# A four-layer GNN on one core: roots, a bias and powers regrouped in the first edge stage, and two stages reordered

**Trace summary.** How to read it: one execution, slowest core, us unless ns; L and a number is a source line. 1 busy time by engine, 2 the same in 40 slices (tenths; PEclk the granted TensorE clock), 3 DMA queues, 4 the chain that set the end, 5 groups by cost and what they waited for, 6 DMA issues and landing times. The chain is left out here.

```text
span 4801.0 us, 61755 instructions
## 1 busy us (share of the span) xinstructions
PE 3689.9 (77%) x15177; PEld 2297.4 (48%) x15177; DVE 3394.1 (71%) x10418; ACT 2215.8 (46%) x4450; POOL 3256.1 (68%) x2850
## 2 busy tenths in 40 slices
PE   5677777738887566649887999999698848687975
PEld 3455555625444455524443555555344447565322
DVE  7887777834555577745553888888776759787964
ACT  1466666612333466523325777777322222222742
POOL 1477878756788466657772888888678766552557
PEclk9898988968999777779999999999899979899988
DMA  3344444432333355534442333333333348685863
GB/s 90 104 124 118 123 117 123 120 85 69 86 88 86 112 178 171 177 101 133 125 129 78 123 127 125 130 126 120 107 103 107 99 143 249 165 187 134 279 199 115
DMA packets 463594, 621.22 MB, mean 129 GB/s; under 512 B 71541, under 2 KB 220204, under 8 KB 463308
## 3 DMA queue, kind: packets, MB, share of 16 engines
q1 hardware_dynamic: 402700, 534.09, 36.0%
q0 software_dynamic: 54912, 83.37, 7.7%
q10 hardware_dynamic: 5696, 0.55, 0.1%
HBM read 402.95 MB, written 218.46 MB: 129 GB/s over the span
## 5 line engine op out<-in xcount | busy, mean ns | idle before, releaser
L1180 PE MATMUL ps<-big,Whh 128*128 128x512 f32 x1176 | 540.0, 595 | 34.2 <-DVE big L1198 30.8
L697 PE MATMUL ps<-W2b,hid 128*128 128x128 f32 x1568 | 245.0, 322 | 198.1 <-DVE rN L882 138.9
L1603 PE MATMUL ps<-big,We 128*128 128x512 f32 x800 | 373.3, 622 | 2.6 <-DVE big L1753 1.6
L1753 DVE SCALAR_TENSOR_TENSOR big<-r2N,zN 128x512 f32<-128x512 f32 x400 | 253.2, 687 | 149.4 <-issue 92.5
L697 PEld LDWEIGHTS ps<-W2b,hid 128*128 128x128 f32 x1568 | 232.2, 232 | 234.8 <-issue 232.9
L1180 PEld LDWEIGHTS ps<-big,Whh 128*128 128x128 f32 x1176 | 211.8, 190 | 254.8 <-issue 252.0
L1213 POOL TENSOR_TENSOR big<-big 128x512 f32<-128x512 f32 x196 | 252.1, 1308 | 80.0 <-ACT big L1207 80.0
L712 ACT ACTIVATE hid<-ps,b 128x512 f32<-128x512 f32 x196 | 133.8, 687 | 296.3 <-PE ps L690 263.1
L594 POOL DMA_INDIRECT me<-node_tab,ix x208 | 216.3, 1040 | 72.6 <-issue 54.5
L601 POOL DMA_INDIRECT meta<-me,rank_ix x208 | 213.9, 1028 | 63.1 <-issue 63.1
L1603 PEld LDWEIGHTS ps<-big,We 128*128 128x128 f32 x800 | 159.0, 201 | 199.8 <-issue 197.9
(11 more groups left out here) (398 smaller groups left out, 11034.9 us busy)
## 6 DMA issues: line engine op xcount, KB each, us to landing
xN<-x_tab SPq DMA_DIRECT2D x196, 256.0 KB, 3.4
h_tab<-yN SPq DMA_DIRECT2D x124, 256.0 KB
krow<-key_row SPq DMA_DIRECT2D x100, 256.5 KB
agg<-in_xt SPq DMA_DIRECT2D x98, 256.0 KB
big<-x_tab SPq DMA_DIRECT2D x98, 256.0 KB
x_tab<-hid SPq DMA_DIRECT2D x98, 256.0 KB
agg<-x_tab SPq DMA_DIRECT2D x98, 256.0 KB
x_tab<-zN SPq DMA_DIRECT2D x98, 256.0 KB, 2.0
```

Of the source, the lines that this page charges most:

```text
L697: last = nc.tensor.matmul(OUT0[:, spans[j]], hid1[g % 2][:, c, spans[j]], W2b[:, c, :], start=(c == 0), stop=(c == 1))
L1180: last = nc.tensor.matmul(bank[:, :], Whh[:, l, c * D:(c + 1) * D], h, start=True, stop=not both)
L1603: last = nc.tensor.matmul(MS[:, :], We[:, l * NTYPE + t, :], masked[g % 2][:, t, :], start=(t == 0), stop=(t == NTYPE - 1))
L1753: last = nc.vector.scalar_tensor_tensor(masked[u][:, t, :], types[u], float(t), hs[u], EQ, MUL)
```

**Timings so far.**

| what | before |
|---|---|
| median of 3 runs | 4817.38 us (4811.28 to 4823.24) |
| the profiled execution | 4802.77 us |
| its span | 4801.0 us |
| PE busy | 3689.9 us (77%) |
| PEld busy | 2297.4 us (48%) |
| DVE busy | 3394.1 us (71%) |
| ACT busy | 2215.8 us (46%) |
| POOL busy | 3256.1 us (68%) |
| first edge stage | about 1030 to 1620 us of the span |
| second layer | about 1620 to 2070 us |
| edge layer, first pass | about 2080 to 2560 us |

**Computes.**

```python
# 50000 nodes, 12500 edges sorted by dst, 128 features, float32
def _L0_gnn_ref(x, edge_index, edge_attr, ...):          # hidden width 256
    msg = jnp.concatenate([x[row], edge_attr], axis=1)
    h = jax.nn.elu(msg @ W1a + b1a) @ W1b + b1b
    summed = jax.ops.segment_sum(h, col, num_segments=n)
    agg = summed / jnp.maximum(counts, 1.0)[:, None]
    z = jnp.concatenate([x, agg], axis=1)
    return jax.nn.elu(z @ W2a + b2a) @ W2b + b2b

def _L1_gnn_ref(x, edge_index, W):
    inv_sqrt = jax.lax.rsqrt(deg + 1.0)                  # deg counts the edges of a source
    xs = x * inv_sqrt[:, None]
    agg = jax.ops.segment_sum(xs[col], row, num_segments=n_nodes) + xs
    out = agg * inv_sqrt[:, None]
    return jnp.matmul(out, W.T)

x = _layernorm(x + _L0_gnn_ref(x, ...))
x = _layernorm(x + _L1_gnn_ref(x, ...))
x = _layernorm(x + _L2_gnn_ref(x, ...))   # two rounds of messages by edge type, each with a GRU
x = _layernorm(x + _L3_gnn_ref(x, ...))   # two sorted-pool layers
```

**Modification.** In `first_edges`, the inverse square roots of the degrees (`inv_e`), computed by GpSimd in 25 pieces, one in each iteration, are computed by VectorE in one chain of 13 instructions at the start, by Newton steps from an integer seed. The bias b2b, added by a product of its own on TensorE, is added by VectorE to the gathered destination rows. The two powers of an iteration, one for each layer norm, become one over twice the columns. In `second_layer`, the edge product (`output`) goes behind the dense products of its iteration, the turned own rows have one PSUM bank instead of two and the dense product two instead of one, and VectorE's `residual` goes behind `dense_second`. In `edge_layer(0)`, source rows are gathered one iteration earlier than the rows of the destination, as they already were in `edge_layer(1)`.

```diff
@@ -1525,11 +1525,13 @@
                         after(pool, src_t, g - 2)
                         for j in range(J):
                             nc.gpsimd.indirect_dma_start(xs[u][:, j, :], None, x2_e if l == 0 else h1_tab, at_index(IX_X2SRC if l == 0 else IX_H1SRC, g + EDGE0, j)).then_inc(xs_in[u].sem, 16)
-                        if l == 0:
-                            after(pool, dst_t, g - 2)
-                            after2(pool, kept, g - 2, 16)
-                            for j in range(J):
-                                nc.gpsimd.indirect_dma_start(xd[u][:, j, :], None, x2_e, at_index(IX_X2DST, g + EDGE0, j)).then_inc(xd_in[u].sem, 16)
+
+                    def gather_own(g):
+                        u = g % 2
+                        after(pool, dst_t, g - 2)
+                        after2(pool, kept, g - 2, 16)
+                        for j in range(J):
+                            nc.gpsimd.indirect_dma_start(xd[u][:, j, :], None, x2_e, at_index(IX_X2DST, g + EDGE0, j)).then_inc(xd_in[u].sem, 16)
 
                     def add_bias(g):
                         u = g % 2
@@ -1556,11 +1558,11 @@
                             nc.gpsimd.indirect_dma_start(x2_tab, at_index(IX_SSRCW, g + EDGE0, j), moved[u][:, j, :], None,
                                                          bounds_check=N - 1, oob_is_err=False).then_inc(scattered[u].sem, 16)
 
-                    if l == 1:
-                        gather(0)
+                    gather(0)
                     for k in range(EGR + 6):
-                        staged(k + l, EGR, gather)
+                        staged(k + 1, EGR, gather)
                         if l == 0:
+                            staged(k, EGR, gather_own)
                             staged(k - 1, EGR, move)
                         if l == 1:
                             staged(k - 4, EGR, add_bias)
@@ -1867,7 +1869,9 @@
             same = [flat(t) for t in xb]
             hid1, hidB = hid2
             r1, x1, x2 = rN, yN, zN
-            (st1, mv1, ve1, rs1, sh1), (st2, mv2, ve2, rs2, sh2) = norm_bufs
+            (st1, mv1, _, _, sh1), (st2, mv2, _, _, sh2) = norm_bufs
+            biased = [hotrow[u][:, 0, :] for u in range(2)]
+            first4, second4 = slice(0, J), slice(J, 2 * J)
             TA, TB, O1, O2 = PS[0], PS[1], PS[6], PS[7]
             H1, H2 = [PS[2], PS[3]], [PS[4], PS[5]]
             halves = [slice(h * P, (h + 1) * P) for h in range(2)]
@@ -1914,30 +1918,23 @@
 
                     def gather_dst(g):
                         after(pool, dst_t, g - 2)
-                        after(pool, sum1_d, g - 3)
+                        after(pool, biased_d, g - 2)
                         for j in range(J):
                             nc.gpsimd.indirect_dma_start(xd[g % 3][:, j, :], None, a["x"], at_index(IX_DST, g + EDGE0, j)).then_inc(dst_in[g % 2].sem, 16)
 
-                    def power1(g):
-                        after(pool, eps1_d, g)
-                        nc.gpsimd.tensor_tensor(rs1[g % 2][:, :, 0], ve1[g % 2][:, :, 0], mhalf[:, 0:J], ALU.pow).then_inc(rstd1_d, 1)
-
-                    def power2(g):
-                        after(pool, eps2_d, g)
-                        nc.gpsimd.tensor_tensor(rs2[g % 2][:, :, 0], ve2[g % 2][:, :, 0], mhalf[:, 0:J], ALU.pow).then_inc(rstd2_d, 1)
-
-                    def inverse_root(g):
-                        piece = inv_e[:, INV_STEP * g:INV_STEP * (g + 1)]
-                        nc.gpsimd.tensor_tensor(piece, piece, mhalf[:, 0:INV_STEP], ALU.pow).then_inc(rooted, 1)
+                    def powers(s):
+                        pool.wait_ge(set_d, 2)
+                        after(pool, eps1_d, min(s, EGR - 1))
+                        after(pool, eps2_d, s - 2)
+                        after(pool, x1_d, min(s - 2, EGR - 1))
+                        after(pool, x2_d, s - 4)
+                        nc.gpsimd.tensor_tensor(rsq[s % 2][:, :], veq[s % 2][:, :], mhalf[:, 0:2 * J], ALU.pow).then_inc(rstd_d, 1)
 
                     gather_src(0)
                     for k in range(EGR + 5):
-                        staged(k - 3, EGR, power1)
-                        staged(k - 5, EGR, power2)
+                        staged(k - 3, EGR + 2, powers)
                         staged(k + 1, EGR, gather_src)
                         staged(k, EGR, gather_dst)
-                        staged(k, EGR, inverse_root)
-                    pool.wait_ge(rooted, EGR)
 
                 @block.tensor
                 def _(pe):
@@ -1985,9 +1982,8 @@
                         after(pe, elu2_d, g)
                         after(pe, sum1_d, g - 1)
                         for j in range(J):
-                            nc.tensor.matmul(O1[:, spans[j]], ones[0:1, 0:P], b2b_bc[0:1, j, :], start=True, stop=False)
                             for c in range(2):
-                                last = nc.tensor.matmul(O1[:, spans[j]], hidB[u][:, c, spans[j]], W2b[:, c, :], start=False, stop=(c == 1))
+                                last = nc.tensor.matmul(O1[:, spans[j]], hidB[u][:, c, spans[j]], W2b[:, c, :], start=(c == 0), stop=(c == 1))
                         last.then_inc(out1_d, 1)
 
                     def turn_x1(g):
@@ -2077,23 +2073,50 @@
                 @block.vector
                 def _(dve):
                     nc.vector.memset(agg[1][:, :, :], 0.0).then_inc(scan_d, 1)
+                    for q in range(2):
+                        nc.vector.memset(veq[q][:, :], 1.0).then_inc(set_d, 1)
+
+                    def inverse_roots():
+                        n = [0]
+
+                        def link(ins):
+                            n[0] += 1
+                            ins.then_inc(root_d, 1)
+                            dve.wait_ge(root_d, n[0])
+
+                        w = 2 * ET
+                        x, seed, y, t = inv_e[:, 0:w], scratch_i[:, 0:w], ef[:, 0:2, :].rearrange("p f t -> p (f t)"), ef[:, 2:4, :].rearrange("p f t -> p (f t)")
+                        link(nc.vector.tensor_scalar(seed, x.bitcast(I32), 1, None, ALU.arith_shift_right))
+                        link(nc.vector.tensor_scalar(seed, seed, -1.0, 1597463007.0, MUL, ADD))
+                        link(nc.vector.tensor_copy(y, seed.bitcast(F32)))
+                        for _ in range(3):
+                            link(nc.vector.tensor_tensor(t, y, y, MUL))
+                            link(nc.vector.scalar_tensor_tensor(t, t, -0.5, x, MUL, MUL))
+                            link(nc.vector.scalar_tensor_tensor(y, t, 1.5, y, ADD, MUL))
+                        link(nc.vector.tensor_copy(x, y))
 
                     def shift1(g):
                         u = g % 2
-                        after(dve, rstd1_d, g)
+                        after(dve, rstd_d, g)
                         after(dve, x1_d, g - 2)
-                        nc.vector.scalar_tensor_tensor(sh1[u][:, :, 0], mv1[u][:, :, 0], -1.0, rs1[u][:, :, 0], MUL, MUL).then_inc(shift1_d, 1)
+                        nc.vector.scalar_tensor_tensor(sh1[u][:, :, 0], mv1[u][:, :, 0], -1.0, rsq[u][:, first4], MUL, MUL).then_inc(shift1_d, 1)
 
                     def shift2(g):
                         u = g % 2
-                        after(dve, rstd2_d, g)
+                        after(dve, rstd_d, g + 2)
                         after(dve, x2_d, g - 2)
-                        nc.vector.scalar_tensor_tensor(sh2[u][:, :, 0], mv2[u][:, :, 0], -1.0, rs2[u][:, :, 0], MUL, MUL).then_inc(shift2_d, 1)
+                        nc.vector.scalar_tensor_tensor(sh2[u][:, :, 0], mv2[u][:, :, 0], -1.0, rsq[u][:, second4], MUL, MUL).then_inc(shift2_d, 1)
+
+                    def add_bias(g):
+                        after2(dve, dst_in, g, per)
+                        after(dve, sum1_d, g - 2)
+                        nc.vector.tensor_tensor(biased[g % 2], xd_flat[g % 3], flat(b2b_bc), ADD).then_inc(biased_d, 1)
 
                     def residual1(g):
                         after(dve, out1_d, g)
+                        after(dve, biased_d, g)
                         after(dve, x1_d, g - 2)
-                        nc.vector.tensor_tensor(flat(r1[g % 2]), O1[:, :], xd_flat[g % 3], ADD).then_inc(sum1_d, 1)
+                        nc.vector.tensor_tensor(flat(r1[g % 2]), O1[:, :], biased[g % 2], ADD).then_inc(sum1_d, 1)
 
                     def residual2(g):
                         after(dve, out2_d, g)
@@ -2126,13 +2149,13 @@
 
                     def eps1(g):
                         after(dve, mv1_d, g)
-                        after(dve, rstd1_d, g - 2)
-                        nc.vector.tensor_scalar(ve1[g % 2][:, :, 0], mv1[g % 2][:, :, 1], EPS, None, ADD).then_inc(eps1_d, 1)
+                        after(dve, rstd_d, g - 2)
+                        nc.vector.tensor_scalar(veq[g % 2][:, first4], mv1[g % 2][:, :, 1], EPS, None, ADD).then_inc(eps1_d, 1)
 
                     def eps2(g):
                         after(dve, mv2_d, g)
```

(40 more changed lines are left out.)

**Effect.** Change in run time: -2.2%.

| | before | after |
|---|---|---|
| median of 8 runs each | 4813.49 us (4785.91 to 4833.25) | 4703.27 us (4698.43 to 4713.93) |
| span of the profiled execution | 4801.0 us | 4702.6 us |
| PE busy | 3689.9 us | 3576.0 us |
| DVE busy | 3394.1 us | 3419.4 us |
| POOL busy | 3256.1 us | 3204.7 us |

The ratio is 0.9776, 95% interval 0.9752 to 0.9800: faster by about 108 us.

The account below looks back on a forecast made before the run. GpSimd was taken to bound the first edge stage, VectorE's wait for TensorE's dense product to slow the second layer. About 45 us each and 0 to 5 us made about 90, less 10 given back: 4,737 us, range 4,700 to 4,780.

Parts of the forecast that it names:

- one of its two causes: First edge stage and second layer: a gain of about 45 us was forecast for each.
- the one that was counted: First edge stage, GpSimd: one root and two powers go, one longer power comes; 1.9 us times 24, about 45 us.
- the half given back: Second layer: half of the 4.4 us wait returns, since the moved edge product delays the next group's dense ones.
- The second bank was credited: Second layer: dense product ahead and a second bank for it together remove half of the 4.4 us, about 45 us.
- GpSimd sets the pace: First edge stage: GpSimd's work and gaps before gathers fill the whole 200 us window, 20.5 us a group.
- the 2.3 us a group taken off GpSimd: First edge stage: a 1.95 us root and two 1.0 us powers go, one 1.66 us power is added.
- the 0.4 us a group taken back: First edge stage: allowance for VectorE's new addition perhaps delaying a gather, and shift and normalisation waiting for the longer power.
- The roots were said to cost nothing: First edge stage: the Newton chain works at the start, while the first gathers run, and costs nothing.
- the source gather ahead: Edge layer's first pass: TensorE is busy 359 of 400 us, so gathering source rows earlier gains little, 0 to 5 us.

**Why the time was forecast rightly, and one of its two causes wrongly.**

**The outcome.** The kernel became 2.24% faster (ratio 0.9776, 0.9752 to 0.9800), 4703 us against a forecast of 4737 us and a range of 4700 to 4780 us. Its main cause is the order in the second layer: on TensorE the edge product now stands behind the dense products, and on VectorE the edge residual behind the dense one. With that order alone in the kernel before, the kernel took 0.9896 of the time (0.9863 to 0.9930), and the stage 407.4 us instead of 472.0; the whole change took it to 404.9. The second cause is b2b, no longer added by a product on TensorE in the first edge stage: alone it gave 0.9929 (0.9905 to 0.9953). The product of the two ratios is 0.9826, and the intervals are too wide to say whether the rest is worth anything.

The forecast was a gain of 80 us on 4817 us; the gain was 108 us, and the time lies 3 us above the lower end of the range. The second layer gave 67 us instead of 45. The first edge stage gave 31 us by the two profiles, up to 45 us against two more profiles of the old stage, where 45 was forecast, but by another part of the change than the one that was counted. That this term came out near was luck.

**Second layer: the mechanism was right, the size too small.** I read that nearly all of VectorE's idle time was its wait for a dense product that stood behind the edge product, 83.6 us in 19 times in 360 us, and that half of the 4.4 us a time would go: 45 us. With the order alone the wait fell to 20.6 us in 275 us, about 1.1 us for each of 18 groups, and the stage lost 64.6 us. The term that was mis-sized is the half given back: I let the moved edge product delay the next group's dense ones. As I read it, TensorE had slack there, since in the same 360 us of the kernel before it had waited 58.7 us for VectorE to read a dense product (total us, times, longest):

```profile
PE ps L2354 <- DVE big L2480: 58.7, 42, 2.1
```

Its granted clock also rose, from 0.75 to 0.85 in this stage, so the same products end sooner; how much of the 20 us between forecast and measurement is the clock was not taken apart. The Trainium skill (TensorE: Matmul & The Clock Gate, Part 1: The HAM clock gate) says that an idle TensorE is gated to half its rate and that activity releases it; by that rule, the trace agrees in direction: 1137 products in 275 us at 0.85, against 1260 in 360 us at 0.75.

**The second bank was credited and gave nothing.** With two banks for the dense product and the old order the kernel took 1.0005 of the time (0.9983 to 1.0027), and VectorE waited 83.9 us, as before. TensorE could run further ahead, but in the old order it had the edge product to do first. With the new order the stage took 407.4 us without the second bank and 404.9 to 410.4 us with it.

**First edge stage: the sum was near, its reason wrong.** The step that failed is "GpSimd sets the pace", and with it that the 2.3 us a group taken off GpSimd are the gain, while the part with b2b stood in the sum only as a cost, within the 0.4 us a group taken back. With only the roots taken off GpSimd, 1.95 us a group, the kernel became slower, 1.0046 (1.0023 to 1.0069), and GpSimd's waits for VectorE's eps (the addition that each power needs) grew from 19.3 us in 420 us to 70.3 us in 400 us. With only the b2b product gone, which takes nothing off GpSimd, the kernel was 34 us faster. GpSimd's work, about 20.5 us a group, was only one of two limits of nearly equal length. The other, as I read the trace, was the chain from eps by GpSimd's power, VectorE's shift and ScalarE's normalisation and copies to TensorE's products and back. The product with ones costs TensorE 2.1 us a group, as this row of the kernel before shows (by line: total busy us, mean ns | idle before):

```profile
L1988 PE MATMUL ps<-b2b_bc,ones 1*128 1x128 f32 x200 | 53.0, 347 | 6.6 <-DVE hid L2154 3.9 <-issue 2.7
```

What misled me is the window: from 1330 to 1530 us GpSimd was indeed full. Outside it, this timeline of the kernel before was in the trace (start us, duration us; in brackets the idle time before):

```profile
1231.80 1.84 POOL L1931 TENSOR_TENSOR inv_e<-inv_e,mhalf 128x9 f32<-128x9 f32 x1
1241.12 1.01 POOL L1923 TENSOR_TENSOR rstd<-vareps,mhalf 128x4 f32<-128x4 f32 x1 [7.49 <-DVE vareps L2130]
1242.11 1.00 POOL L1927 TENSOR_TENSOR rstd<-vareps,mhalf 128x4 f32<-128x4 f32 x1
1259.74 2.26 POOL L1931 TENSOR_TENSOR inv_e<-inv_e,mhalf 128x9 f32<-128x9 f32 x1
1261.99 1.01 POOL L1923 TENSOR_TENSOR rstd<-vareps,mhalf 128x4 f32<-128x4 f32 x1
```

GpSimd had done its roots and stood for 7.5 us before a power; the next one came at once. In the kernel before, three groups of 23.2, 24.8 and 26.3 us stood among 18 of 20 to 21 us, and GpSimd waited 5.4, 5.6 and 7.5 us for eps in them. Two more profiles of the same stage had five and six of the long ones and took 11 to 14 us longer. With b2b added by VectorE, GpSimd had no such wait, and each of the 21 groups from the first power to the 22nd took 19.4 to 20.7 us: 428.7 us together, against 445.4 us before and 458.9 and 458.3 us in the two other profiles. That steadiness is 17 to 30 us of the gain. The rest of the 34 us that the stage lost lies before the first power and after the last of these groups, where single profiles of the old stage differ by 10 and by 8 us.

**The roots were said to cost nothing, and gave nothing either.** Once the b2b product is gone, GpSimd does set the pace, and taking off the roots shortens a group, as the forecast said: with the roots put back into the kernel after, those 21 groups took 432.0 us instead of 409.0. That is 1.1 us a group and not 1.95, because without the roots GpSimd stood for 16.5 of 408 us, 0.8 us a group, before the joined power. But with the roots put back the first power came 65.6 us after the first gather instead of 85.5, so the kernel took 4709.91 us against 4703.27, ratios 0.9795 (0.9772 to 0.9819) and 0.9776 (0.9752 to 0.9800), which can't be told apart. The Newton chain itself took 4.9 us while the first gathers ran; with it moved into the middle of the stage the start was as late (85.7 us) and the ratio 0.9787 (0.9763 to 0.9811).

**Edge layer.** 0 to 5 us were expected of the source gather ahead. The three profiles with it took 506 to 515 us, the five without it 511 to 519 us; that is within what one profile differs from the next, and it was not timed by itself.

**Open.** Why the start is late without roots between the gathers: ScalarE waits for something that the profile calls remote and does not name; in the one profile where this was read, its input had ended 17 us before. The three kernels without the roots are also the three with the Newton chain in VectorE's program. The joined power was not tried alone; between the kernel with b2b alone moved and the whole change with the roots put back it is the only difference in this stage, and the 21 groups took 428.7 and 432.0 us, so no gain shows. In the second layer the move on TensorE and the one on VectorE were made together, and the clock's share was not measured.

**What to carry to other kernels.**

Where an engine is full in a quiet window, look at the pace of single groups over the whole stage: if some are several us longer and that engine waits in them, a second limit of nearly the same length is there, and shortening the first may give nothing until the second is shorter. Where an engine with most of the busy time has one wait a group, first see what stands in front of the awaited work in its producer's order. Two moved lines, one on each engine, gave 65 us of a stage here, and a second bank gave nothing. And measure the first groups apart from the rest, because a faster steady pace can be bought with a later start.

**What the runs showed of the hardware.**

The length of the start went with what GpSimd does between its gathers. With a root of about 2 us after each 12 gathers, the first power came 64.8 to 78.0 us after the first gather; without it, 85.5 to 88.5 us, with waits of 15 to 17 us on ScalarE that the profile calls remote, where the five others had at most 10.7 us of these. The late start cost 19.9 us, about as much as the 23.0 us that 21 shorter groups brought. Why is open.

A nearly equal busy share of TensorE went with different granted clocks. With the roots alone off GpSimd it was busy for 165.1 of 200 us at a granted clock of 0.91, with 629 products; in the kernel before it was busy for 161.5 of 200 us at 0.98, with 659. The greater busy time was less work at a slower clock. The roots are not what lowered it: in the two other kernels that leave this stage as before, TensorE was busy for 163.6 and 161.5 us of the same window at 0.91, with 625 and 615 products. So the clock of one and the same stage differs from profile to profile, and its busy share must be read beside the clock.
